# The second MoE layers and the attention between them: attention's statistics and normalisation in pieces, the router's key in one operation, and new slot tables

### Which function is being tuned?

```python
x = x + 0.5 * ffn0(ln(x))          # scaled linear layer
x = x + linear_attention(ln(x))    # gated recurrence over time
x = x + 0.5 * ffn0(ln(x))
x = x + 0.5 * experts(ln(x))
x = x + attn(ln(x))
x = x + 0.5 * experts(ln(x))

def experts(src):                  # 16 heads of 8, 4 experts, FF 512
    q, k, v = src @ Wq + bq, src @ Wk + bk, src @ Wv + bv
    a = softmax(q k^T / sqrt(8)) v @ Wo + bo
    x = layer_norm(src + a)                          # "z", then "xs"
    keys = x @ router_w + router_b                   # one number a token
    e = floor(keys) mod 4                            # "key", "ranks", "place"
    return layer_norm(x + (relu(x @ W1[e] + b1[e]) @ W2[e] + b2[e]))

def attn(x):                       # one head of 128 channels
    k, q, v = (layer_norm(x @ W + b) * g + beta for each of three)
    return softmax(k q^T) v + x    # sums over the rows of 256
```

### Which lines change?

- Attention's statistics of 12 vectors, one item before (a_rawst), become four items of three (a_rst0 to a_rst3) and a rest; the normalisation becomes four items, one a tile (a_norm0 to a_norm3), and the two readers of it wait for all four.
- The reciprocal of attention's sums becomes an item of its own (a_rec).
- The router's product with its weight row and the row sum, two operations over four tiles, become four operations, one a tile, that do both; the sum's item at slot key1 then only waits.
- The tables AT, START, TAIL, ATTN, BANKS and LAST_BANKS have new numbers. Steps 0 to 2 get a table of their own (EARLY), and so does step 16 (LATE); TAIL is left with the steps 17 to 19.

The diff, with most of the tables and the asserts on them left out:

```diff
-AT = {"x_stats": 0, "x_moments": 0, "x_rstd": 0, "y0": 3, "y1": 5, "x_turn": 6, "yt": 7, "q": 9, "qev": 9, "k": 11,
...
-      "sums1": 3, "divide1": 5, "copy1": 2, "anT": 9, "anc": 9, "wo": 13, "z": 13, "z_stats": 13, "z_moments": 14,
-      "z_rstd": 15, "zn0": 15, "zn1": 18, "xs": 21, "key0": 21, "key1": 24, "key2": 26, "key3": 28, "key4": 28,
-      "ranks": 30, "place0": 30, "place1": 30, "place2": 31, "place3": 32, "scatter": 0, "xd0": 13, "xd1": 14,
...
-      "gather": 1, "acc": 15, "acc_stats": 18, "acc_moments": 18, "acc_rstd": 15, "en0": 20, "en1": 24, "eg": 26,
+AT = {"x_stats": 0, "x_moments": 0, "x_rstd": 0, "y0": 2, "y1": 3, "x_turn": 6, "yt": 6, "q": 9, "qev": 11, "k": 11,
...
+      "sums1": 3, "divide1": 5, "copy1": 1, "anT": 9, "anc": 9, "wo": 13, "z": 13, "z_stats": 13, "z_moments": 14,
+      "z_rstd": 14, "zn0": 18, "zn1": 21, "xs": 16, "key0": 22, "key1": 22, "key2": 23, "key3": 24, "key4": 24,
+      "ranks": 30, "place0": 30, "place1": 31, "place2": 31, "place3": 32, "scatter": 0, "xd0": 14, "xd1": 15,
...
+      "gather": 3, "acc": 17, "acc_stats": 18, "acc_moments": 19, "acc_rstd": 14, "en0": 22, "en1": 24, "eg": 17,
+      "x_add": 27}
+TAIL = AT | {"x_stats": 16, "x_moments": 11, "x_rstd": 13, "y0": 3, "y1": 7, "x_turn": 8, "yt": 13, "q": 15,
...
+      "zn1": 20, "xs": 20, "key1": 25, "key2": 25, "key3": 27, "key4": 30, "ranks": 37, "place0": 37, "place1": 37,
+      "place2": 38, "place3": 38, "scatter": 3, "xd0": 15, "xt1": 15, "weights": 4, "up1": 15, "up2": 19, "up3": 19,
+      "up5": 27, "up6": 32, "relu2": 19, "relu3": 21, "relu5": 29, "relu6": 34, "down0": 17, "down1": 17, "down2": 21,
+      "down4": 30, "down5": 35, "down6": 37, "take0": 28, "take1": 31, "gather": 6, "acc": 12, "acc_stats": 12,
+      "acc_moments": 18, "acc_rstd": 20, "en0": 20, "en1": 26, "eg": 21, "x_add": 31}
...
-TAIL = AT | {"x_turn": 7, "rest10": 6, "rest11": 12, "k_mid": 15, "rest21": 15, "v1": 4, "yr": 24, "max0": 14,
...
-      "xs": 20, "key0": 17, "key1": 17, "key2": 18, "key3": 24, "key4": 25, "place0": 32, "place1": 32, "place2": 34,
-      "place3": 35, "scatter": 2, "xd0": 14, "xd1": 15, "xt0": 13, "xt1": 16, "weights": 3, "up0": 15, "up3": 21,
-      "relu0": 15, "relu3": 21, "down1": 20, "down4": 26, "down5": 27, "take0": 27, "gather": 3, "acc": 12,
-      "acc_stats": 16, "acc_moments": 17, "acc_rstd": 16, "en1": 22, "eg": 22, "x_add": 28}
...
-ATTN = {"a_stats": 155, "a_rstd": 154, "a_scale": 157, "a_yx": 155, "a_turn": 161, "a_yt": 161, "a_proj0": 164,
-      "a_proj1": 165, "a_proj2": 168, "a_proj3": 170, "a_raw0": 164, "a_raw1": 165, "a_raw2": 167, "a_raw3": 170,
-      "a_rawst": 171, "a_rawrs": 165, "a_norm": 176, "a_vg": 177, "a_kT0": 178, "a_kT1": 180, "a_kc0": 178,
-      "a_kc1": 180, "a_s0": 181, "a_s1": 186, "a_max0": 183, "a_max1": 186, "a_exp0": 184, "a_exp1": 190,
-      "a_pT0": 186, "a_pT1": 191, "a_pc0": 186, "a_pc1": 191, "a_av": 194, "a_fin": 194}
+ATTN = {"a_stats": 155, "a_rstd": 154, "a_scale": 157, "a_yx": 169, "a_turn": 159, "a_yt": 159, "a_proj0": 163,
+      "a_proj1": 165, "a_proj2": 167, "a_proj3": 167, "a_raw0": 163, "a_raw1": 165, "a_raw2": 167, "a_raw3": 167,
+      "a_rst0": 168, "a_rst1": 169, "a_rst2": 170, "a_rst3": 170, "a_rawst": 171, "a_rawrs": 172, "a_norm0": 176,
+      "a_norm1": 176, "a_norm2": 176, "a_norm3": 176, "a_vg": 190, "a_kT0": 178, "a_kT1": 179, "a_kc0": 179,
+      "a_kc1": 179, "a_s0": 183, "a_s1": 186, "a_max0": 182, "a_max1": 186, "a_exp0": 184, "a_exp1": 188,
+      "a_pT0": 191, "a_pT1": 192, "a_pc0": 189, "a_pc1": 191, "a_av": 193, "a_fin": 193, "a_rec": 190}
-BANKS = {"x_turn": 6, "q": 7, "k": 6, "v": 0, "m0T": 0, "m1T": 6, "sums0": 0, "sums1": 7, "anT": 6, "wo": 0,
-      "ranks": 0, "xd0": 6, "xd1": 7, "up0": 6, "up1": 6, "up2": 6, "up3": 6, "up4": 6, "up5": 6, "up6": 6,
-      "down0": 7, "down4": 7, "a_turn": 7, "a_proj0": 0, "a_proj1": 6, "a_proj2": 0, "a_proj3": 0, "a_kT0": 6,
-      "a_kT1": 6, "a_s0": 0, "a_s1": 0, "a_pT0": 6, "a_pT1": 6, "a_av": 0}
+BANKS = {"x_turn": 0, "q": 7, "k": 6, "v": 0, "m0T": 0, "m1T": 6, "sums0": 0, "sums1": 7, "anT": 6, "wo": 7,
+      "ranks": 0, "xd0": 0, "xd1": 7, "up0": 0, "up1": 6, "up2": 6, "up3": 6, "up4": 6, "up5": 6, "up6": 6,
+      "down0": 7, "down4": 7, "a_turn": 6, "a_proj0": 0, "a_proj1": 6, "a_proj2": 7, "a_proj3": 0, "a_kT0": 6,
+      "a_kT1": 0, "a_s0": 0, "a_s1": 0, "a_pT0": 6, "a_pT1": 7, "a_av": 7}
...
-                slots = START if n < 0 else AT if n < UNITS else TAIL
+                slots = START if n < 0 else EARLY if n < 3 else AT if n < UNITS else LATE if n == UNITS else TAIL
...
                         if (p := due(f"a_kT{h}", g)) is not None:
                             at = AT_BANK[f"a_kT{h}", p]
-                            pe.wait_ge(V.norm12, 2 * p + 1)
+                            pe.wait_ge(V.norm12, 4 * p + 4)
                             turn(room(at), RAW[:, :, h, :], V.kqT)
...
                     if i == 0:
                         dve.wait_ge(A.x1, c + 1)
-                        dve.tensor_tensor(KP[:, :, :], XS[c % 2][:, :, :], row4("rw"), ALU.mult).then_inc(E.keyed, 1)
+                        for t in range(TP):
+                            last = dve.tensor_tensor_reduce(out=KP[:, t, :], in0=XS[c % 2][:, t, :], in1=row("rw"),
+                                                            scale=1.0, scalar=0.0, op0=ALU.mult, op1=ALU.add,
+                                                            accum_out=key[0][:, t:t + 1])
+                        last.then_inc(E.keyed, 1)
                     if i == 1:
                         dve.wait_ge(E.keyed, c + 1)
-                        link(dve.tensor_reduce(key[0][:, :], KP[:, :, :], AX_X, ALU.add))
                     if i == 2:
                         link(dve.tensor_scalar(kint[:, :], key[0][:, :], row("rb")[:, 0:1], None, ALU.add))
                         link(dve.scalar_tensor_tensor(out=key[1][:, :], in0=key[0][:, :], scalar=row("rb")[:, 0:1],
@@ -2195,8 +2240,6 @@
                 def attention(g):
 
                     if (p := due("a_fin", g)) is not None:
-                        dve.wait_ge(V.e, 4 * p + 4)
-                        dve.reciprocal(rsum[:, :], esum[:, :]).then_inc(V.sumr, 1)
                         dve.wait_ge(V.sumr, p + 1)
                         dve.wait_ge(V.av, p + 1)
                         dve.wait_ge(V.yx, p + 1)
@@ -2206,6 +2249,9 @@
                                                             scalar=rsum[:, t:t + 1], in1=X[:, p * TP + t, :],
                                                             op0=ALU.mult, op1=ALU.add)
                         last.then_inc(x_of[5], 1)
+                    if (p := due("a_rec", g)) is not None:
+                        dve.wait_ge(V.e, 4 * p + 4)
+                        dve.reciprocal(rsum[:, :], esum[:, :]).then_inc(V.sumr, 1)
                     for b in range(2):
                         if (p := due(f"a_max{b}", g)) is not None:
                             dve.wait_ge(V.s, 2 * p + (1 + b))
@@ -2214,22 +2260,17 @@
                             dve.tensor_reduce(nmx[:, 2 * b:2 * b + 2],
                                               bank[AT_BANK[f"a_s{b}", p]][:, :].rearrange("p (u t) -> p u t", u=2), AX_X,
                                               ALU.max, negate=True).then_inc(V.nmx, 1)
-                    if (p := due("a_norm", g)) is not None:
-                        dve.wait_ge(V.rstd12, p + 1)
-                        for kinds in ((0, 1), (2,)):
-                            for t in range(TP):
-                                for k in kinds:
-                                    u = 3 * t + k
-                                    last = dve.tensor_scalar(RAW[:, t, k, :], RAW[:, t, k, :], mean12[:, u:u + 1],
-                                                             rs12[:, u:u + 1], ALU.subtract, ALU.mult)
+                    for t in range(TP):
+                        if (p := due(f"a_norm{t}", g)) is not None:
+                            dve.wait_ge(V.rstd12, p + 1)
+                            for k in range(3):
+                                u = 3 * t + k
+                                last = dve.tensor_scalar(RAW[:, t, k, :], RAW[:, t, k, :], mean12[:, u:u + 1],
+                                                         rs12[:, u:u + 1], ALU.subtract, ALU.mult)
                             last.then_inc(V.norm12, 1)
                     if (p := due("a_rawst", g)) is not None:
-                        dve.wait_ge(V.biased, 4 * p + 4)
-                        link = Link(dve, V.link_b, p, 3)
-                        for u in range(12):
-                            last = dve.bn_stats(st12[:, u, :], RAW[:, u // 3, u % 3, :])
-                        link(last)
-
+                        link = Link(dve, V.link_b, p, 6, TP)
+                        dve.wait_ge(V.link_b, 6 * p + TP)
                         dve.tensor_tensor(dif12[:, :], st12[:, :, 1], st12[:, :, 4], ALU.subtract)
```

(51 more changed lines are left out.)

### What does the profiler show before the change?

The page is one execution under the profiler, slowest core; times in us unless marked ns, Lnnn a source line. Parts: engine busy times, 40 slices in busy tenths (PEclk is TensorE's granted clock), DMA queues, the critical chain, the costliest instruction groups (busy, mean ns, idle before and its releaser), DMA issues.

```text
span 1386.5 us, 29723 instructions
## 1 busy us (share of the span) xinstructions
PE 1101.5 (79%) x10496; PEld 713.0 (51%) x10496; DVE 933.9 (67%) x2961; ACT 807.7 (58%) x1818; POOL 651.9 (47%) x679
## 2 busy tenths in 40 slices
PE   3799999987446669789888888888888887889752
PEld 3576666665312226455555555555455554555552
DVE  6567777766355576778888887778888766674321
ACT  4666565645215557666676766667676666577432
POOL 5434444445532134546555455645646454354452
PEclk9799999997556879989999999999999999899777
DMA  8000000000221224333334233333423344232223
GB/s 274 9 2 2 2 2 1 2 2 1 82 81 48 71 96 139 118 108 97 117 112 130 78 110 112 118 96 112 126 82 106 114 121 141 91 102 91 92 89 88
DMA packets 116338, 116.69 MB, mean 84 GB/s; under 512 B 9289, under 2 KB 100041, under 8 KB 116041
## 3 DMA queue, kind: packets, MB, share of 16 engines
q1 hardware_dynamic: 103336, 76.41, 17.8%
q0 software_dynamic: 11008, 36.81, 8.3%
q10 hardware_dynamic: 1848, 1.57, 0.4%
HBM read 73.01 MB, written 42.15 MB: 83 GB/s over the span
## 4 chain that ended last, share of the span: by engine, by line
PE 36%; DVE 27%; POOL 10%; issue 9%; DMA 6%; ACT 6%; SPq 4%; ACTq 0%; POOLq 0%; DVEq 0%
DVE NM L2170 8%; PE bank L1629 4%; PE bank L1651 4%; PE bank L1590 3%; PE bank L1604 3%; DMA scr_m<-MH 2%; PE bank L1409 2%; DVE st L2082 2%; SPq L715 2%; DVE RAW L2223 2%; PE bank L1351 2%; DVE st L2230 1%; POOL rs L846 1%; PE bank L1421 1%; POOL scr_x L949 1%
## 5 line engine op out<-in xcount | busy, mean ns | idle before, releaser
L2170 DVE TENSOR_REDUCE NM<-bank 128x2 f32<-128x512 f32 x512 | 342.1, 684 | 137.2 <-PE bank L1657 132.8
L1183 ACT ACTIVATE PBS<-bank 128x512 f32<-128x512 f32 x512 | 299.5, 600 | 217.0 <-PE bank L1651 213.9
L1651 PE MATMUL bank<-QS,KS 50*128 50x256 bf16 x1024 | 198.7, 286 | 87.8 <-DVE NM L2170 40.5
L846 POOL TENSOR_TENSOR rs<-ve,half 128x4 f32<-128x4 f32 x80 | 81.6, 1020 | 354.9 <-DVE ve L2091 265.7
L1657 PE MATMUL bank<-KS,QS 48*128 48x256 bf16 x1024 | 204.7, 294 | 17.1 <-DMA KS<-scr_k 8.8
L1651 PEld LDWEIGHTS bank<-QS,KS 50*128 50x128 bf16 x1024 | 63.3, 96 | 223.3 <-issue 106.4
L1629 PE MATMUL bank<-PBS,V 128*32 128x256 f32 x2048 | 151.5, 418 | 0.7 <-ACT PBS L1183 0.7
L949 POOL DMA_INDIRECT scr_x<-XS,POS x64 | 63.6, 994 | 60.5 <-DVE POS L2145 39.5
L1165 ACT ACTIVATE HB<-bank,W 128x128 f32<-128x128 f32 x256 | 73.3, 375 | 32.2 <-PE bank L1590 32.2
L1629 PEld LDWEIGHTS bank<-PBS,V 128*32 128x32 f32 x2048 | 56.6, 116 | 53.5 <-issue 22.6
L1590 PE MATMUL bank<-XT,W 128*128 128x128 f32 x512 | 77.5, 299 | 4.8 <-ACT HB L1165 2.7
(11 more groups left out here) (296 smaller groups left out, 2541.1 us busy)
## 6 DMA issues: line engine op xcount, KB each, us to landing
QS<-scr_q SPq DMA_DIRECT2D x64, 192.0 KB
KS<-scr_k SPq DMA_DIRECT2D x60, 192.0 KB
XD<-scr_x SPq DMA_DIRECT2D x16, 448.0 KB
scr_q<-PQ SPq DMA_DIRECT2D x32, 192.0 KB, 2.1
scr_k<-PQ SPq DMA_DIRECT2D x30, 192.0 KB, 2.1
scr_q<-PQ SPq DMA_DIRECT2D x32, 128.0 KB, 1.9
scr_y<-YB SPq DMA_DIRECT2D x16, 256.0 KB, 2.3
scr_k<-PQ SPq DMA_DIRECT2D x30, 128.0 KB, 1.9
```

The source lines that it names most:

```text
L846: pool.tensor_tensor(rs_[:, :], ve_[:, :], half[:, 0:ve_.shape[1]], ALU.pow).then_inc(rstd_sem, 1)
L1183: act.activation(PB[i % PB_SLOTS][:, :, :], bank[1 + i % 2][:, :].rearrange("p (k t) -> p k t", k=2), ACT.Exp).then_inc(A.e, 1)
L1651: last_s = pe.matmul(bank[1 + s % 2][:, k * T:(k + 1) * T], KS[(n - 1) % 2][r, b, s // 2, k * P:(k + 1) * P], QS[(n - 1) % 2][r, b, s // 2 ...
L2170: dve.tensor_reduce(NM[:, 2 * b + qt, h:h + 3:2], bank[3 + i % 2][:, :].rearrange("p (u t) -> p u t", u=2), AX_X, ALU.max, negate=True).th ...
```

### How fast was the old version?

| what | value |
|---|---|
| time, median of 3 (lowest to highest) | 1387.07 us (1378.71 to 1390.81) |
| the profiled execution's own time | 1388.31 us |
| its span, first to last instruction | 1386.5 us |
| granted TensorE clock, mean | 0.896 of full |
| PE busy | 1101.5 us, 79% |
| VectorE (DVE) busy | 933.9 us, 67% |
| ScalarE (ACT) busy | 807.7 us, 58% |
| GpSimd (POOL) busy | 651.9 us, 47% |

### Did it help?

The edit cost 0.57% of the run time.

The changed kernel takes 1393.03 us (median of 20 runs, 1380.49 to 1401.57), the kernel before 1383.16 us (20 runs, 1376.4 to 1390.81): a ratio of 1.0057, 95% interval 1.0038 to 1.0077. It is slower by about half a per cent. The profiled execution took 1395.05 us, with a span of 1393.2 us.

The account below looks back on a forecast made before the run. The prediction took a relay between PE, VectorE and ScalarE, not one engine, to bound the kernel. Minus 20, minus 4 and plus 2 us gave 1365 us, discounted to 1368 us, range 1340 to 1394.

Parts of the forecast that it names:

- About 20 us less from the router's key: Router's key: shorter XS wait, cheaper product and row sum save nearly 3 us in each of 16 steps, half on path.
- 4 us from statistics in pieces and the separate reciprocal; 2 us given back.: Attention: split statistics and separate reciprocal save 4 us over eight steps; one-slot normalisation and turn's wait cost 2 us.
- The ends are worth little.: Start and tail: little gain, as 8.03 us before the last scatter is unexplained and last ranks still follow the earlier feed-forward.
- The strongest way to the other side: GpSimd or PE wait in order for later slots: New tables: in-order waits add 2 us in each of 16 steps, about 1419 us; slower by over 1% had chance 0.17.
- Half of each saving on the path: Key and attention steps: half of nearly 3 us in 16 steps and of 1 us in eight shortens the kernel.

### Why was the prediction wrong?

**The main cause.** The change made VectorE's small operations meet GpSimd's operations, and VectorE then stands still: for one operation of GpSimd in most places, for a whole run of four (5.2 us) in attention's statistics. In the eight steps that carry the attention this added to VectorE's busy time 30.2 us in one operation alone (eight squares of 128x12 numbers, 31.6 us instead of 1.4), 14.2 us in the normalisation YV and 16.5 us in two operations on the key. PE waited 51.4 us for VectorE's maxima, not 15.8. Breaking up one of these runs, with five numbers of GpSimd's tables, made the changed kernel take 1351.14 us, 2.3% less than before; three useless operations on GpSimd in each of eight steps then brought it back to 1379.29 us. The new tail table cost another 6 us or so: with the old one the stretch after the last exponential took 91.8 us and not 97.4, and the changed kernel 1385.06 us, as before the change. So the holds ate the gain, and the tail made the small loss.

**"About 20 us less from the router's key": the step that failed.** The prediction added a shorter wait for XS, the router's input, to a cheaper product and row sum, and put what the moved items do to each other on VectorE and GpSimd at nothing. The savings came as sized: the wait for XS fell from 3.7 to 2.2 us a step, and product and sum went from 2.41 us (13.9 + 5.4 us in eight steps) to 1.26 us (7.4 + 2.7). But the price of the product, 1.735 us, was not that of a product: the sum AC<-XS,AC, of the same shape and also with both inputs in SBUF, takes 0.680 us in the same steps, and the product itself took 0.683 us in them when the kernel before was given GpSimd's new slots alone, so that GpSimd did nothing beside it. The rest was a hold. In the kernel before, at 659.49 us, the product ran beside GpSimd's operation on YR (659.41 to 660.67) and ended at 661.23. The prediction took these 1.735 us as the cost of the operation, and so had no term for other operations that would be held after their items moved. In the changed kernel the two operations that follow the key were held by GpSimd's two operations on AC: 20.1 us in eight steps, not 3.6. So the key lost 16.5 us again, against 11.6 us less wait and 9.2 us less work.

**"4 us from statistics in pieces and the separate reciprocal; 2 us given back."** The prediction counted attention's statistics in four items and its reciprocal as an item of its own as a gain, and the normalisation in one slot as a small loss. The direction was right: the statistics' pieces kept 0.278 us an operation, and the wait for the reciprocal, 6.0 us in these steps, went. What stood beside them undid it: the rest of the statistics, seven operations of 0.17 us, met GpSimd's run and took 5 us more in each step, 49.5 us in eight steps and not 9.7.

**"The ends are worth little."** The prediction put start and tail at nothing. The tail was not nothing: 7.2 us more after the last exponential. Up to the end of step 4 the changed kernel took 6.7 us less and in the steps 13 to 16 6.2 less, which is no more than these stretches differ between runs. That the last unit's ranks still follow the feed-forward of the unit before was right; why the tail got longer was not followed further.

**"The strongest way to the other side: GpSimd or PE wait in order for later slots."** The prediction's main risk, a wait of GpSimd, had the right engine and the wrong mechanism. GpSimd's wait for ScalarE's slot 21 did not hurt, since VectorE waited less for XS than before. GpSimd hurt by working, not by waiting: the old kernel with GpSimd's new slots alone took 1414.3 us, and of the 29.1 us that it lost over eight steps 21.1 were VectorE's busy time.

**Half of each saving on the path.** The prediction counted half of what VectorE saves as time of the kernel. In the old kernel, with 18% of VectorE idle in these steps (88.5 of 481.4 us), that was a plausible share, but the runs show no fixed one. With GpSimd's run broken up 35.9 us less of VectorE's busy time made the steps 36.2 us shorter, and with X alone moved back 14.1 us less made them 12.4 us shorter. But with the rest of the statistics moved on VectorE 14.8 us less gained 0.5 us, and with all of GpSimd's slots as before 34.0 us less went with steps that were 7.2 us longer: there new waits took the place of the holds.

What stays open: each of the five numbers was not tried alone, apart from X, which gave 12.4 of the 36.2 us. Moving the rest of the statistics three slots later on VectorE instead gained nothing in these steps (493.3 us): the holds went over to a cast, and a wait for GpSimd's power came up. How much of the loss comes by way of PE's granted clock, which fell from 0.98 to 0.94 in these steps, was not separated from the holds.

The Trainium skill has the mechanism on its page "SBUF — State Buffer", section "Who interferes with whom": VectorE's second pair of SBUF ports is GpSimd's only one and is an exclusive lock; operations with two SBUF inputs need it, and cast and tensor_scalar can, and in the modes in which these do, whoever issues first keeps the pair for the whole instruction while the other blocks. The traces agree on who is held (two-input operations, tensor_scalar and cast) and who is not (statistics at 0.278 us, maxima at 0.683). The Trainium skill speaks of one whole instruction; here a two-input operation was held over four instructions of GpSimd, 5.21 us, and a cast over two, 2.49 us, and the measurement decides. That the port is what holds them no run here shows; the runs show who is held, beside what, and for how long.

### What carries over to other kernels?

Before an operation's duration is used as its price, look for the same operation and shape elsewhere in the trace: one that takes 1.7 us here and 0.7 there may be held; if GpSimd works beside the long ones alone, it will be cheap or dear according to its neighbours on GpSimd, not its size. When a table moves items of GpSimd, or of VectorE, read both engines' timelines side by side: runs of GpSimd's sums and products should fall on a stretch in which VectorE reduces, takes statistics or reads PSUM, as long as nobody then waits for their results: putting all of GpSimd's slots back at once took 1398.33 us. A hold counts as busy time, so a rise of busy time with unchanged work is the sign of it.

### What had not been expected of the hardware

- A hold can last over several operations of GpSimd: 4.74 to 5.37 us over four (V, the two rests, X), 3.51 to 4.18 us over three. But this is no rule of gapless work: GpSimd's operation on YR follows its second one on AC without a gap in the records (it begins at 657.84 us, the other ends at 657.88), and VectorE's operation on the key, held by AC, was through at 657.90. What ends a hold stays open. In the hold shown above the record of the held operation begins 0.47 us before that of GpSimd's first one, which no run here explains. With a gap of some 0.08 us between two operations of GpSimd (its two on AC) one of VectorE's gets through, and the next is held again: two in turn, of 1.2 and 1.3 us.
- GpSimd's power held nobody that ran within its records: beside it (2.3 to 2.5 us for 128x12 numbers, 1.0 us for 128x4) casts of 128x512 took 0.41 to 0.43 us and operations on RAW 0.33 to 0.34 us, as they do alone.
- The size of the held operation does not matter: 128x4 and 128x12 numbers are held like a cast of 128x512 (up to 2.493 us) or a product of 128x512 (1.735 us).
- GpSimd's issues of indirect DMAs held nobody in the statistics: with the run broken up, the seven small operations ran beside such an issue in seven of the eight steps, at 0.17 to 0.26 us each.
- The fused product and row sum is two instructions on VectorE, 0.289 us for 128x128 and 0.082 us to read the sum. Without holds, four pairs (1.26 us) cost about what one product of 0.68 us and one sum of 0.68 us cost.
